# A new order of the last group's instruction listings in an attention kernel

**Profile.** The page is one execution under the profiler, slowest core; times in us unless marked ns, Lnnn a source line. Parts: engine busy times, 40 slices in busy tenths (PEclk is TensorE's granted clock), DMA queues, the critical chain, the costliest instruction groups (busy, mean ns, idle before and its releaser), DMA issues.

```text
span 746.1 us, 18044 instructions
## 1 busy us (share of the span) xinstructions
PE 715.0 (96%) x5700; PEld 582.8 (78%) x5700; DVE 468.9 (63%) x1185; ACT 332.1 (45%) x859; POOL 303.0 (41%) x325
## 2 busy tenths in 40 slices
PE   7897989999999999999999999999999999998977
PEld 7794757788888888787888788887878887885657
DVE  3624367667676757576676757575767667576662
ACT  2323553635463544536354545345354545454501
POOL 7222343535352443525343534345253435344501
PEclk9897899999999999999999999999999999999997
DMA  9889325216171715234161717162442617171121
GB/s 364 335 141 177 99 52 121 67 38 150 35 170 36 171 42 137 76 96 118 50 144 43 160 36 173 42 160 53 110 104 55 144 36 163 28 176 37 59 63 43
DMA packets 75142, 80.31 MB, mean 108 GB/s; under 512 B 11352, under 2 KB 74072, under 8 KB 74208
## 3 DMA queue, kind: packets, MB, share of 16 engines
q1 hardware_dynamic: 75104, 79.82, 42.0%
HBM read 36.07 MB, written 10.49 MB: 62 GB/s over the span
## 4 chain that ended last, share of the span: by engine, by line
PE 88%; DVE 4%; DMA 3%; issue 3%; ACT 1%; POOL 1%; SPq 0%; POOLq 0%; DVEq 0%; ACTq 0%
PE bank L403 20%; PE bank L405 18%; PE bank L404 18%; PE bank L508 6%; PE bank L536 6%; PE bank L526 5%; PE bank L475 4%; PE bank L476 3%; PE bank L477 3%; DMA w_tmp<-Wk_ip_dram 3%; PE bank L567 2%; PE bank L612 1%; PE bank L444 1%; PE bank L494 1%; PE bank L544 0%
## 5 line engine op out<-in xcount | busy, mean ns | idle before, releaser
L1724 POOL TENSOR_TENSOR e_lo<-expT,e_hi 73x512 fp32r<-73x512 f32 x160 | 206.7, 1296 | 341.0 <-ACT e_hi L883 341.0
L1295 DVE TENSOR_TENSOR prod<-bank,expT 78x512 f32<-78x512 f32 x160 | 109.1, 682 | 65.3 <-PE bank L405 51.7
L929 ACT ACTIVATE expT<-bank 73x512 f32<-73x512 f32 x160 | 94.3, 589 | 108.4 <-PE bank L508 108.3
L403 PE MATMUL bank<-att_hi,wo_lo 128*128 128x256 f32 x400 | 117.9, 295 | 5.2 <-DVE y L1404 3.2
L403 PE MATMUL bank<-x_hi,wq_lo 128*128 128x256 f32 x400 | 114.8, 287 | 4.5 <-issue 4.0
L405 PE MATMUL bank<-x_hi,wq_hi 128*128 128x256 f32 x400 | 114.1, 285 | 0.0
L405 PE MATMUL bank<-att_hi,wo_hi 128*128 128x256 f32 x400 | 114.0, 285 | 0.0
L404 PE MATMUL bank<-att_lo,wo_hi 128*128 128x256 f32 x400 | 114.0, 285 | 0.0
L404 PE MATMUL bank<-x_lo,wq_hi 128*128 128x256 f32 x400 | 114.0, 285 | 0.0
L883 ACT ACTIVATE e_hi<-expT 73x512 fp32r<-73x512 f32 x160 | 100.3, 627 | 23.4 <-PE bank L405 23.2
L1283 DVE TENSOR_REDUCE rowmax<-bank 128x4 f32<-128x292 f32 x160 | 73.0, 457 | 31.2 <-PE bank L477 29.6
(11 more groups left out here) (141 smaller groups left out, 1363.6 us busy)
## 6 DMA issues: line engine op xcount, KB each, us to landing
stack<-q_hi SPq DMA_DIRECT2D x160, 128.0 KB, 3.7
x_in<-xT_dram SPq DMA_DIRECT2D x17, 640.0 KB, 5.6
stack<-q_lo SPq DMA_DIRECT2D x80, 128.0 KB, 3.7
y<-xT_dram SPq DMA_DIRECT2D x80, 128.0 KB, 4.3
yT_dram<-y SPq DMA_DIRECT2D x80, 128.0 KB, 1.7
w_tmp<-Wk_dram SPq DMA_DIRECT2D x2, 1280.0 KB, 8.5
w_tmp<-Wk_ip_dram SPq DMA_DIRECT2D x1, 2560.0 KB, 20.3
w_tmp<-Wv_dram SPq DMA_DIRECT2D x1, 2560.0 KB, 8.7
```

Source lines behind the costliest of these rows:

```text
L403: nc.tensor.matmul(out, w_lo, v_hi, start=start, stop=False)
L929: act.activation(expT[0:T, p % RING, :, :], st_ps[0:T, :].rearrange("p (a s) -> p a s", a=2), ACT.Exp, scale=SCALE).then_inc(s["exp_done"], 1)
L1295: dve.tensor_tensor(prod[:, p % 2, :, :], gram_ps[0:UROWS, :].rearrange("p (a s) -> p a s", a=2), expT[0:UROWS, p % RING, :, :], ALU.mult) ...
L1724: pool.tensor_tensor(e_lo[:, p % LBUF, :, :], expT[0:T, p % RING, :, :], e_hi[:, p % EBUF, :, :].bitcast(F32), ALU.subtract).then_inc(s["e ...
```

**Timings so far.**

| what | us |
|---|---|
| time, median of 3 runs | 750.43 (747.71 to 752.72) |
| the profiled execution | 748.05 |
| its span | 746.1 |
| TensorE matmuls busy | 715.0 (96% of the span) |
| VectorE busy | 468.9 (63%) |
| ScalarE busy | 332.1 (45%) |
| GpSimd busy | 303.0 (41%) |
| TensorE's share of the chain that ended last | 88% |

**Task.**

```python
q = heads(hidden_states @ W_q)
scores_t = jnp.einsum('bhsd,bhtd->bhst', q, k_t) * attn_scale
probs_t = jax.nn.softmax(scores_t, axis=-1)
text_out = jnp.einsum('bhst,bhtd->bhsd', probs_t, v_t)
attn_scores = jnp.einsum('bhsd,bhnd->bhsn', q, k_ip) * attn_scale
qsem = _l2norm(jnp.einsum('bhst,bte->bhse', probs_t, text_ehs))
sem = jnp.einsum('bhse,bne->bhsn', qsem, _l2norm(ip_ehs))
probs_ip = jax.nn.softmax(attn_scores + SEM_SCALE * sem, axis=-1)
probs_ip = probs_ip * spatial_mask[None, None, :, None]
ip_out = jnp.einsum('bhsn,bhnd->bhsd', probs_ip, v_ip)
out = (text_out + IP_SCALE * ip_out) @ W_out + b_out + residual
```

**Patch.** Only the functions `last` change, on the sync engine, TensorE, ScalarE, VectorE and GpSimd. The same steps stand in a new order; none is added or left out, and no semaphore, tile or bank changes. TensorE's listing:

```diff
             def last(n, o, q):
                 st(n, 0)
-                gram_before(n, PAIRS - 1)
                 values_before(n, KC - 1)
                 st(n, 1)
+                gram_before(n, PAIRS - 1)
                 output(n, 2)
+                gram(n, 0)
+                sums_before(n, KC - 1)
+                values(n, 0)
                 st(n, 2)
-                values(n, 0)
-                sums_before(n, KC - 1)
-                gram(n, 0)
                 statistics(n)
                 st(n, 3)
+                gram(n, 1)
                 st(n, 4)
-                output(n, 3)
-                gram(n, 1)
-                gram(n, 2)
                 sums(n, 0)
                 st(n, 5)
+                gram(n, 2)
+                output(n, 3)
                 gram(n, 3)
+                st(n, 6)
+                values(n, 1)
                 output(n, 4)
-                st(n, 6)
+                sums(n, 1)
                 gram(n, 4)
                 weights(n)
-                sums(n, 1)
-                values(n, 1)
                 st(n, 7)
...
+                sums(n, 3)
+                gram(n, 8)
+                output(n, 0)
+                gram_before(o, PAIRS - 1)
+                sums_before(o, KC - 1)
                 values(n, 3)
-                sums(n, 3)
-                output(n, 0)
-                gram(n, 8)
+                statistics(o)
                 output(n, 1)
-                gram_before(o, PAIRS - 1)
-                values_before(o, KC - 1)
                 output(o, 2)
-                sums_before(o, KC - 1)
-                statistics(o)
+                weights(o)
                 output(o, 3)
-                output(o, 4)
-                weights(o)
                 image(o, 0)
                 image(o, 1)
+                output(o, 4)
+                image(o, 2)
+                image(o, 3)
+                values_before(o, KC - 1)
+                image(o, 4)
                 part(o, 0)
-                image(o, 2)
                 part(o, 1)
-                image(o, 3)
                 part(o, 2)
-                image(o, 4)
                 part(o, 3)
                 part(o, 4)
```

VectorE's listing, where `output` is the finish of a chunk:

```diff
                 product_before(n, PAIRS - 1)
+                output(n, 2)
                 product(n, 0)
-                output(n, 2)
                 norm(n)
+                product(n, 1)
                 root(n)
-                product(n, 1)
+                product(n, 2)
                 recip(n)
-                product(n, 2)
+                logit(n)
                 output(n, 3)
-                logit(n)
                 product(n, 3)
...
+                product(n, 8)
                 output(n, 0)
-                product(n, 8)
-                output(n, 1)
                 product_before(o, PAIRS - 1)
-                output(o, 2)
                 norm(o)
                 root(o)
+                output(n, 1)
                 recip(o)
-                output(o, 3)
                 logit(o)
                 weight(o)
+                output(o, 2)
                 weight_low(o)
-                output(o, 4)
+                output(o, 3)
                 scale_text(o, 0)
...
                 add_image(o, 2)
+                output(o, 4)
                 scale_text(o, 3)
```

ScalarE's copies, GpSimd's rests and the sync engine's stores and residual loads follow the same order; on the sync engine, for example:

```diff
                 residual(n, 0)
                 residual(n, 2)
-                residual(n, 1)
-                residual(n, 3)
-                stored(n, 4)
+                stored(n, 0)
+                stored(o, 2)
                 residual(n, 4)
```

More of the change, by code:

```diff
@@ L366, in last @@
                 stored(n, 3)
+                residual(n, 3)
                 stored(n, 2)
+                residual(n, 1)
+                stored(n, 4)
                 residual(n, 0)
                 residual(n, 2)
-                residual(n, 1)
-                residual(n, 3)
-                stored(n, 4)
+                stored(n, 0)
+                stored(o, 2)
                 residual(n, 4)
-                stored(n, 0)
                 stored(n, 1)
+                residual(o, 2)
+                residual(o, 0)
+                residual(o, 1)
+                stored(o, 4)
                 stored(o, 3)
[L377 to L380, removed]
+                residual(o, 4)
                 residual(o, 3)
-                stored(o, 4)
-                residual(o, 4)
+                stored(o, 1)
+                stored(q, 2)
+                stored(q, 3)
                 stored(o, 0)
-                stored(o, 1)
-                stored(q, 3)
-                stored(q, 2)
                 stored(q, 4)
@@ L839, in last @@
                 st(n, 7)
                 image(n, 0)
+                st(n, 8)
+                gram(n, 5)
                 image(n, 1)
-                gram(n, 5)
-                st(n, 8)
+                sums(n, 2)
+                gram(n, 6)
                 image(n, 2)
-                gram(n, 6)
+                st(n, 9)
+                values(n, 2)
                 image(n, 3)
-                values(n, 2)
-                sums(n, 2)
+                gram(n, 7)
                 image(n, 4)
-                gram(n, 7)
@@ L851, in last @@
-                st(n, 9)
+                sums(n, 3)
[3 more added lines that the diff above has]
+                sums_before(o, KC - 1)
                 values(n, 3)
-                sums(n, 3)
-                output(n, 0)
-                gram(n, 8)
+                statistics(o)
                 output(n, 1)
-                gram_before(o, PAIRS - 1)
-                values_before(o, KC - 1)
                 output(o, 2)
-                sums_before(o, KC - 1)
@@ L1159, in last @@
                 high(n, 0)
+                values_before(n, KC - 1)
                 exps(n, 1)
-                values_before(n, KC - 1)
                 high(n, 1)
+                statistics(n)
                 exps(n, 2)
-                statistics(n)
                 high(n, 2)
@@ L1167, in last @@
                 exps(n, 4)
+                values(n, 0)
                 high(n, 3)
+                exps(n, 5)
                 high(n, 4)
-                values(n, 0)
+                high(n, 5)
+                exps(n, 6)
+                values(n, 1)
                 exps_weights(n)
-                exps(n, 5)
-                high(n, 5)
                 weights(n)
-                exps(n, 6)
+                exps(n, 7)
                 high(n, 6)
+                exps(n, 8)
+                high(n, 7)
                 split(n, 0)
-                exps(n, 7)
-                values(n, 1)
                 split(n, 1)
+                high(n, 8)
                 moved(n, 0)
                 split(n, 2)
-                high(n, 7)
-                exps(n, 8)
+                split(n, 3)
+                exps(n, 9)
+                split(n, 4)
+                high(n, 9)
                 values(n, 2)
-                split(n, 3)
+                statistics(o)
+                values(n, 3)
                 moved(n, 1)
[L1188 to L1194, removed]
                 exps_weights(o)
@@ L1579, in last @@
                 product_before(n, PAIRS - 1)
+                output(n, 2)
                 product(n, 0)
-                output(n, 2)
                 norm(n)
+                product(n, 1)
                 root(n)
-                product(n, 1)
+                product(n, 2)
                 recip(n)
-                product(n, 2)
+                logit(n)
                 output(n, 3)
-                logit(n)
                 product(n, 3)
                 weight(n)
+                product(n, 4)
                 weight_low(n)
+                scale_text(n, 0)
                 output(n, 4)
-                scale_text(n, 0)
                 add_image(n, 0)
-                product(n, 4)
+                product(n, 5)
                 scale_text(n, 1)
                 add_image(n, 1)
-                product(n, 5)
                 scale_text(n, 2)
                 add_image(n, 2)
+                product(n, 6)
                 scale_text(n, 3)
                 add_image(n, 3)
-                product(n, 6)
+                product(n, 7)
                 scale_text(n, 4)
                 add_image(n, 4)
-                product(n, 7)
+                product(n, 8)
                 output(n, 0)
-                product(n, 8)
-                output(n, 1)
                 product_before(o, PAIRS - 1)
-                output(o, 2)
                 norm(o)
                 root(o)
+                output(n, 1)
                 recip(o)
-                output(o, 3)
                 logit(o)
                 weight(o)
+                output(o, 2)
                 weight_low(o)
-                output(o, 4)
+                output(o, 3)
                 scale_text(o, 0)
@@ L1625, in last @@
                 add_image(o, 2)
+                output(o, 4)
                 scale_text(o, 3)
+                scale_text(o, 4)
                 add_image(o, 3)
-                scale_text(o, 4)
```

(8 more changed lines are left out.)

**After the run.** The kernel now needs 0.69% less time.

| | before | after |
|---|---|---|
| lowest to highest of 20 runs, us | 747.71 to 753.5 | 740.6 to 755.98 |
| median of 20 runs, us | 750.49 | 753.34 |
| ratio to before (95% interval) | | 0.9931 (0.9908 to 0.9953) |
| the profiled execution, us | 748.05 | 745.28 |
| its span, us | 746.1 | 743.4 |

Thirteen of the 20 runs after took 752.6 to 756.0 us at a mean granted clock of 0.957 to 0.964 and are left out of the ratio, which stands on the seven of 740.6 to 749.2 us (clock 0.972 to 0.981). Over those the change is worth 0.69%, or 750.49 x 0.0069 = 5.2 us; over all 20 the median of 753.34 us is 0.38% above that of before.

The account below looks back on a forecast made before the run. TensorE was taken to bound the loop, but the last group's chain the changed stretch. Terms: -4.0 (earlier turn) + 1.0 (chunks) + 0.5 (text values) - 1.5 (first half) = -4.0 us, or 746.4 us, between 740.5 and 751.0 us.

Parts of the forecast that it names:

- The turn of the statistics comes about 4.0 us earlier, and the first half gains another 1.5 us: Last group's listing: two output chunks move behind the statistics' turn, 4.0 us earlier; products ahead of roots gain 1.5 us.
- VectorE's chain to the weights keeps its about 8.5 us: From the statistics' turn to the weights' turn, VectorE's norms, roots and logits stay at about 8.5 us.
- The idle piece of 3.22 us: TensorE's longest idle piece, ahead of the output chunk at 720.87 us, was to be lost; 3.22 us.
- The chunks behind the weights fill waits and leave 1.0 us as cost, the text values 0.5 us: Between weights' turn and parts, two chunks (4.0 us) fill ScalarE and GpSimd waits; 1.0 us cost, moved text values 0.5.
- A filled tail could hold the clock up in the parts: In the output's five parts at the end, a higher clock was named the way to a larger gain, without a size.
- The slower way: early steps wait and chunks run at the low clock, about 753 us: Early steps wait 3.0 us, late chunks at low clock give back 4.0; about 753 us; slower by over 1%: 0.05.

**Why the sum came out and its steps did not.**

The measured outcome, 0.9931 over seven of the 20 runs, is 5.2 us for the 4.0 us forecast. Its main cause is the new order itself in the last 75 us: two output chunks and three image products stand where TensorE used to wait, and the five parts run together at full clock. In the two traces, from the last turn of the row maxima on, 75.21 us became 71.68 us, 3.53 us less. By an estimate from the stages, about 2.1 us of that are the order and 1.4 us the clock, which won 3.0 us in the parts and lost 1.6 us in the early part of the listing. Waits were filled in one place and opened in others: between the weights and the first part TensorE idled 0.18 us for 2.72 us, but from the statistics to the weights 4.39 for 3.22 us and ahead of the statistics 5.69 for 4.89 us. The size of the gain hangs on how long TensorE's clock stays at half in that early part: the other 13 runs took 752.6 to 756.0 us, more than the median of 750.49 us before.

- *The turn of the statistics comes about 4.0 us earlier, and the first half gains another 1.5 us*: this step failed. The turn came 1.70 us earlier (42.87 for 44.57 us). The condition, that the work ahead of it stays bound by TensorE, did not hold: a gram product waited 1.73 us for a VectorE product behind the roots, and the clock stood at half for 6.6 us. The old order has such a wait too (1.70 us, then one of 0.58 us), and half clock for 3.4 us behind them, so the change lost half of the 3.2 us between the two, 1.6 us, to the clock. Without that the stage would have gained 3.3 us. In the kernel with that idle piece filled with useless matmuls, where the clock was at half for 3.4 us as before the change, the stage took 41.07 us, 3.5 us less, and nine runs all took 742.9 to 748.8 us (ratio 0.9952). So some 3.4 of the 5.5 us were there, half of that was lost to the clock, and 2 us were forecast too much.
- *VectorE's chain to the weights keeps its about 8.5 us*: held, 8.60 for 8.67 us. TensorE's idle time in it does not matter; filled, it left the stage at 8.60 us, and neither does its clock: the old order took 8.67 us with half clock under its second chunk and 8.58 us without. The idle piece of 3.22 us was not lost, as the prediction says; it became two of 2.36 and 2.02 us, behind which the clock stayed up.
- *The chunks behind the weights fill waits and leave 1.0 us as cost, the text values 0.5 us*: right in size. From the weights to the first part the time rose by 2.98 us, but 1.4 us of it are three image products (12 matmuls of 0.12 us) that came ahead of the parts too and are taken back in the next stage; 1.6 us are left for the 1.5 us forecast.
- *A filled tail could hold the clock up in the parts*: left out of the sum, and it happened. The stage of the parts fell from 17.52 to 12.78 us. Of these 4.74 us, 1.4 us are the image products gone from it; before, the parts ran at half clock from 728.58 to about 734.6 us, and half of these 6.0 us is 3.0 us. That more than this comes from the clock there is not borne out: with the idle pieces of the old order filled so that it stood at 1.00, the traced execution, the fastest of ten, took 2.62 us less from the turn of the maxima on, but over ten runs the kernel took 0.9993 of its time (0.9971 to 1.0015), at most 2.2 us less, the cost of the useless matmuls included.
- *The slower way: early steps wait and chunks run at the low clock, about 753 us*: its time was met by 13 of the 20 runs, and its early half is real; the late chunks ran at full clock in the trace. The new listing up to the image products with the old one behind it took 1.0100 of the time before, with the clock at half for 28 us behind the same early wait. With the late idle pieces of the new order filled instead of the early one, six of ten runs still took 754 to 756 us and four 748 to 749 us.

Two errors of opposite sign, 3.8 us too much gain ahead of the turn (5.5 forecast, 1.7 measured) and 3.3 us too little behind it (1.5 us of cost forecast, -0.07 + 2.98 - 4.74 = -1.83 us measured), left the sum near the truth. That is luck: the second error is mostly the clock in the parts, which the sum left out.

Why the clock comes back early or late behind the early steps is not settled. With the early idle piece filled, it had fallen ahead of that piece and was up again before the first useless matmul. Nor is there a trace of the whole change with the long stretch at half clock; that stretch was seen in the kernel with the new listing up to the image products. Neither half of the change pays alone (1.0024 behind the last scores, 1.0100 ahead of them), but each half alone also makes a seam with a wait of its own, so the two do not add up to the whole.

The Trainium skill, page "TensorE: Matmul & The Clock Gate", section "HAM oscillation — how this bites in real kernels", tells of a kernel whose waits for DMA are long enough to throttle TensorE again, so that its next matmuls start at the low clock. The trace after agrees in kind, with 0.50 from 691.0 to 697.6 us behind a wait of 1.73 us. But the wait cannot be the whole reason: in the kernel with it filled, the clock fell behind idle pieces of at most 0.46 us.

**What to carry to other kernels.**

When steps that fill waits are moved from an early to a late place, count what the early place loses at half clock, not only the wait that opens there: a wait of 1.7 us was followed by 3.4, 6.6 or 28 us at half clock in three kernels. Compare traces from the last point that both kernels reach by the same code, and look at how the runs are spread: one median over two groups of runs hides both. A wait for an engine that works in order need not go when one step is moved ahead; here the step that then stood behind took it over (1.73 us became 4.76 us).

**What the runs showed of the hardware.**

Some short VectorE steps stretched while GpSimd subtracted. In the trace after, two steps of the roots took 1.22 and 1.17 us where their like take 0.20 us, each until a GpSimd subtraction ended. The timeline of VectorE:

```profile
686.23 0.20 DVE L1213 SCALAR_TENSOR_TENSOR tmp<-nrm,rno 128x40 f32<-128x40 f32 x1
686.47 1.22 DVE L1214 TENSOR_TENSOR tmp<-tmp,rno 128x40 f32<-128x40 f32 x1
687.72 0.20 DVE L1215 SCALAR_TENSOR_TENSOR rno<-tmp,rno 128x40 f32<-128x40 f32 x1
687.95 1.17 DVE L1213 SCALAR_TENSOR_TENSOR tmp<-nrm,rno 128x40 f32<-128x40 f32 x1
...
689.62 0.69 DVE L1295 TENSOR_TENSOR prod<-bank,expT 78x512 f32<-78x512 f32 x1
```

and that of GpSimd:

```profile
686.33 1.29 POOL L1724 TENSOR_TENSOR e_lo<-expT,e_hi 73x512 fp32r<-73x512 f32 x1 [1.13 <-ACT e_hi L883]
687.78 1.28 POOL L1724 TENSOR_TENSOR e_lo<-expT,e_hi 73x512 fp32r<-73x512 f32 x1 [0.15 <-ACT e_hi L883]
```

The subtractions end at 687.62 and 689.06 us, the two steps at 687.69 and 689.12 us. The product at 689.62 us, for which TensorE waited 1.73 us, comes 1.02 + 0.97 = 2.0 us later by this, an estimate, about as much as TensorE waited. In the trace before, the roots of the same group ran from 684.15 to 686.66 us, between two subtractions (one to 683.73 us, one from 686.63 us), and each of their steps took 0.18 to 0.20 us. The Trainium skill, page "GPSIMD Engine Reference", section "1. Specifications", says that GpSimd shares its SBUF interfaces with VectorE, and that they collide with VectorE instructions that have two SBUF inputs; the two stretched steps are of this kind, and the trace agrees. In the kernel with the early product ahead of the roots, a step with one input (TENSOR_SCALAR) took 1.28 us for 0.18 us too; why is not shown. The section names VectorE's two-port mode as a second case, and no trace shows whether that step ran in it.
